# Group norm, quantized 1x1 convolution and residual on 8 cores: the stream's last eight units in halves, with squares in PSUM, and six units kept on chip instead of four

**Trace summary.** One profiled execution on the slowest core, in us unless ns is written; L12 is line 12 of the kernel. 1 busy time (PEld: TensorE's weight loads), 2 busy tenths in 40 slices (PEclk: granted clock), 3 DMA queues, 4 the chain that ended last, 5 costly groups with the idle time before them and its releaser, 6 DMA issues.

```text
span 943.9 us, 9594 instructions; the slowest of 8 cores (940.2 to 943.9 us)
## 1 busy us (share of the span) xinstructions
PE 634.4 (67%) x2185; PEld 362.5 (38%) x2185; DVE 757.0 (80%) x469; ACT 719.8 (76%) x1040; POOL 641.7 (68%) x527
## 2 busy tenths in 40 slices
PE   3877667677776777677777767766776777366660
PEld 2544444444444444444444444544444444100000
DVE  2888877788887788778777777988898888899990
ACT  2979778778887778778788869877787788588760
POOL 4988778788887888778788877887887888000000
PEclk9999999999999999999999999999999999655555
DMA  8999999999999999999999999999999999989998
GB/s 274 342 343 338 329 345 340 339 334 343 341 342 326 341 339 336 333 345 342 331 340 342 345 331 341 342 341 327 343 340 340 332 342 306 318 302 326 349 350 301
DMA packets 43989, 315.22 MB, mean 334 GB/s; under 512 B 5024, under 2 KB 5024, under 8 KB 6048
## 3 DMA queue, kind: packets, MB, share of 16 engines
q1 hardware_dynamic: 43776, 314.59, 97.9%
q10 hardware_dynamic: 160, 0.03, 0.0%
HBM read 281.05 MB, written 33.55 MB: 333 GB/s over the span
## 4 chain that ended last, share of the span: by engine, by line
SPq 52%; DMA 22%; DVE 11%; issue 6%; ACT 3%; PE 2%; POOL 2%; DVEq 0%; ACTq 0%; POOLq 0%
SPq L295 51%; DMA slots<-others 18%; DVE slots L562 7%; DMA slots<-own 5%; DVE levels L509 2%; POOL slots L350 2%; PE product L594 2%; ACT slots L400 1%; ACT levels L418 1%; DVE levels L553 1%; PE product L620 1%; DVE stats L525 0%; ACT product L397 0%; SPq L287 0%; DVE stats L471 0%
## 5 line engine op out<-in xcount | busy, mean ns | idle before, releaser
L350 POOL TENSOR_TENSOR slots<-slots 128x512 f32<-128x512 f32 x512 | 639.8, 1273 | 161.6 <-DMA slots<-others 129.8
L594 PE MATMUL product<-slots,levels 128*128 128x256 f32 x2048 | 567.1, 401 | 222.1 <-POOL slots L350 186.8
L509 DVE TENSOR_REDUCE levels<-slots 128x1 f32<-128x2048 f32 x224 | 508.7, 2283 | 147.7 <-ACT slots L400 146.7
L594 PEld LDWEIGHTS product<-slots,levels 128*128 128x128 f32 x2048 | 352.0, 191 | 436.8 <-issue 408.0
L400 ACT ACTIVATE slots<-slots,levels 128x2048 f32<-128x2048 f32 x224 | 448.6, 2003 | 21.3 <-ACT product L397 0.8
L397 ACT ACTIVATE product<-product 128x256 f32<-128x256 f32 x224 | 82.2, 367 | 137.2 <-PE product L594 135.6
L525 DVE TENSOR_REDUCE stats<-slots 128x1 f32<-128x2048 f32 x64 | 145.5, 2276 | 0.0
L418 ACT ACTIVATE levels<-slots,stats 128x1024 int16<-128x1024 f32 (+1 forms) x66 | 79.4, 1213 | 18.5 <-PE product L620 17.3
L620 PE MATMUL product<-levels,w_lhsT 128*128 128x512 bf16 x128 | 65.1, 608 | 37.3 <-DVE levels L553 37.2
L562 DVE SCALAR_TENSOR_TENSOR slots<-product,stats,slots 128x1024 f32<-128x1024 f32 (+1 forms) x66 | 82.2, 1246 | 1.2 <-PE product L620 0.9
L372 ACT ACTIVATE product<-slots,stats 128x2048 f32<-128x2048 f32 x32 | 62.5, 1954 | 0.5 <-ACT product L381 0.2
(11 more groups left out here) (61 smaller groups left out, 22.0 us busy)
## 6 DMA issues: line engine op xcount, KB each, us to landing
slots<-others SPq DMA_DIRECT2D x224, 1024.0 KB, 33.4
slots<-own SPq DMA_DIRECT2D x44, 1024.0 KB, 32.9
out<-slots SPq DMA_DIRECT2D x28, 1024.0 KB, 23.6
out<-slots SPq DMA_DIRECT2D x8, 512.0 KB, 3.6
slots<-weight ACTq DMA_DIRECT2D x2, 16.0 KB, 7.9
```

Of the source, the lines that this page charges most:

```text
L350: pool.tensor_tensor(folded[i % 2][:, to:to + ADDED], held(item)[:, a:a + ADDED], held(item)[:, b:b + ADDED], ALU.add).then_inc(pair_folde ...
L509: nc.vector.tensor_reduce(peaks[:, OWN_BATCHES + n:OWN_BATCHES + n + 1], held(item), AX_X, ALU.max).then_inc(reduced, 1)
L594: mm = pe.matmul(to, sums, folded[i % 2][:, at:at + FOLD], start=opens and at == 0, stop=closes and at + FOLD == PAIRS * ADDED)
```

**Timings so far.**

- time, median of 3 runs: 943.53 us (942.58 to 943.54)
- profiled execution's own time: 945.46 us
- its span, slowest core: 943.9 us (all cores 940.2 to 943.9)
- busy: PE, DVE, ACT, POOL: 634.4, 757.0, 719.8, 641.7 us
- read and written: 281.05 MB and 33.55 MB, 333 GB/s over the span
- chain that ended last: 52% in the wait of the loading queue at L295, 22% in transfers, 11% DVE

**Computes.**

```python
# x is (16, 64, 256, 256) float32, weight is (64, 64, 1, 1)
def _gn(v, G=32, eps=1e-5):
    B_, C_, H_, W_ = v.shape
    g = v.reshape(B_, G, C_ // G, H_, W_)
    m = jnp.mean(g, axis=(2, 3, 4), keepdims=True)
    s = jnp.var(g, axis=(2, 3, 4), keepdims=True)
    return ((g - m) / jnp.sqrt(s + eps)).reshape(v.shape)

def _act_quant(x):              # one scale for the whole tensor
    xc = jnp.clip(x, -8.0, 8.0)
    s = jnp.maximum(jnp.max(jnp.abs(xc)), 1e-8) / 127.0
    return jnp.clip(jnp.round(xc / s), -127.0, 127.0) * s

def _weight_quant(w):           # ternary, one scale for each output channel
    s = jnp.maximum(jnp.mean(jnp.abs(w), axis=(1, 2, 3), keepdims=True), 1e-8)
    return jnp.clip(jnp.round(w / s), -1.0, 1.0) * s

out = x + conv1x1(_act_quant(_gn(x)), _weight_quant(weight))
```

**Modification.** The stream's last eight units come as 16 halves of 128x1024 from an input of their own, two to a slot, each with its own load semaphore. For a half the mean is summed by a small reduction on VectorE from TensorE's sums (not by ScalarE), the squares go to one of two PSUM buffers instead of in place, so ScalarE's squares of half n wait for VectorE's reduction of half n-2, and the slot is free for the next load once the squares are made. KEPT goes from 4 to 6: six SPLIT units stay on chip, 10 are read again (5 early, 5 late), and the ring ends at 4 slots. The last two SPLIT units are loaded right behind the last whole stream unit (number 215), ahead of the halves, and the WHOLE units are spread from stream unit 149 on. The variances are closed in four parts (after units 141 and 181, after the WHOLE batch, and at the end) instead of two. The order in which VectorE works is set by the list `reductions`.

```diff
-KEPT = 4
-FOLD_SLOT_TURN = 2
-CLOSED_LATE = 6
+KEPT = 6
+FOLD_SLOT_TURN = 3
-WHOLE_FROM = 159
-STATS = 132
+WHOLE_FROM = 149
+CLOSED = (140, 180)
+HALF = UNIT // 2
+HALF_FOLD = FOLD // 2
+HALVED_UNITS = 8
+STATS = 136
...
+    UNITS = others.shape[0]
+    HALVES = halves.shape[0]
+    N = UNITS + HALVES
...
+    LAST = [("own", SPLIT, j) for j in range(UNITS_OF - 2, UNITS_OF)]
+    own_after.update({item: UNITS - 1 for item in LAST})
     items = []
-    for n in range(N):
+    for n in range(UNITS):
         items.append(("stream", n))
-        items += after.get(n, [])
+        items += [item for item, at in own_after.items() if at == n]
+    items += [("half", UNITS + m) for m in range(HALVES)]
...
+    whole_ended = own_after["own", WHOLE, UNITS_OF - 1] + 1
+    closings = [slice(0, CLOSED[0]), slice(CLOSED[0], CLOSED[1]), slice(N + WHOLE, N + WHOLE + 1),
+                slice(CLOSED[1], N + SPLIT + 1)]
+    product_after = {CLOSED[0] + 1: 0, CLOSED[1] + 1: 1, whole_ended + 3: 2}
+    sums_after = {whole_ended + 1: WHOLE, UNITS + 2: SPLIT}
+    peaks_after = {whole_ended + 2: WHOLE, UNITS + 3: SPLIT}
...
             reductions.append(("max", item))
             owed.append(("min", item))
         else:
+
+            if item[1] == UNITS - 1:
+                reductions += [("mean", UNITS), ("mean", UNITS + 1)]
+            elif UNITS < item[1] < N - 1:
+                reductions.append(("mean", item[1] + 1))
             reductions += [("squares", item)] + owed[:1]
             owed = owed[1:]
...
+                elif old is not None and old[0] == "half":
+
+                    sp.wait_ge(squared, squared_at[old])
                 elif old is not None:
 
                     sp.wait_ge(reduced, reduced_at[old])
...
-                for f in range(PAIRS):
+                for f in range(1 if item[0] == "half" else PAIRS):
...
+                if item[0] == "half":
+
+                    act.wait_ge(half_mean_ready, n - UNITS + 1)
+                    if n < UNITS + 2:
+
+                        act.wait_ge(squared, squared_at[own_squares_order[-1]])
+                    else:
+
+                        act.wait_ge(reduced, reduced_at["half", n - 2])
+                    nc.scalar.activation(half_squares[n % 2], held(item), ACT.Square, bias=neg_means[:, col],
+                                         accum_out=square_sums[:, col]).then_inc(squared, 1)
...
-                    nc.vector.tensor_reduce(peaks[:, OWN_BATCHES + n:OWN_BATCHES + n + 1], held(item), AX_X,
+                    nc.vector.tensor_reduce(peaks[:, n:n + 1], held(item) if n < UNITS else half_squares[n % 2], AX_X,
                                             ALU.max).then_inc(reduced, 1)
...
+                    if n in sums_after:
+                        own_sums(sums_after[n])
+                    if n in peaks_after:
+                        own_peaks(peaks_after[n])
+                    if n - 2 in product_after:
+                        k = product_after[n - 2]
+                        over_variances(k)
+                        if k < 2:
+                            to = COLS + k
+                            then(nc.vector.tensor_reduce(peaks[:, to:to + 1], peaks[:, closings[k]], AX_X, ALU.max))
+                elif what == "mean":
+                    n = item
+                    dve.wait_ge(item_summed, at_item["half", n] + 1)
+                    nc.vector.tensor_reduce(neg_means[:, n:n + 1], parts_ps[n % 2][:, 0:HALF_FOLD], AX_X,
+                                            ALU.add).then_inc(half_mean_ready, 1)
...
+            def over_variances(k):
+                at = closings[k]
+                dve.wait_ge(var_ready, k + 1)
+                for t in {2: (WHOLE,), 3: (SPLIT,)}.get(k, ()):
+                    own_at, col = slice(t, t + 1), slice(N + t, N + t + 1)
+                    nc.vector.tensor_scalar(var_eps[:, col], var_eps[:, col], shift_sq[:, own_at], None,
                                             ALU.subtract).then_inc(own_var_ready, 1)
...
+                    dve.wait_ge(own_var_ready, k - 1)
+                    then(nc.vector.reciprocal(recip_own[:, own_at], var_eps[:, col]))
+                    one(peaks[:, col], peaks[:, col], recip_own[:, own_at], None, ALU.mult)
```

More of the change, by code:

```diff
@@ L50, with preact_quant_conv_kernel @@
 CLIP = 8.0
-def preact_quant_conv_kernel(nc, own, others, weight, out):
+def preact_quant_conv_kernel(nc, own, others, halves, weight, out):
     OWN_BATCHES, UNITS_OF = own.shape[0], own.shape[1]
@@ L67, in preact_quant_conv_kernel, with side @@
     SPLIT, WHOLE = 0, 1
[L70 to L75, removed]
+    UNITS = others.shape[0]
+    HALVES = halves.shape[0]
+    N = UNITS + HALVES
+    own_after = {("own", t, j): first + max(j - 1, 0) * every
+                 for t, first, every in ((SPLIT, SPLIT_FROM, SPLIT_EVERY), (WHOLE, WHOLE_FROM, WHOLE_EVERY))
+                 for j in range(UNITS_OF)}
+    LAST = [("own", SPLIT, j) for j in range(UNITS_OF - 2, UNITS_OF)]
+    own_after.update({item: UNITS - 1 for item in LAST})
     items = []
-    for n in range(N):
+    for n in range(UNITS):
         items.append(("stream", n))
-        items += after.get(n, [])
+        items += [item for item, at in own_after.items() if at == n]
+    items += [("half", UNITS + m) for m in range(HALVES)]
     at_item = {item: i for i, item in enumerate(items)}
-    assert max(after) < SOON - 2 and SPLIT_FROM + (UNITS_OF - 2) * SPLIT_EVERY < WHOLE_FROM
+    assert HALVES % 2 == 0 and UNITS % 2 == 0
+    def side(item):
+        return item[1] % 2 if item[0] == "half" else 0
+    whole_ended = own_after["own", WHOLE, UNITS_OF - 1] + 1
[4 more added lines that the diff above has]
+    peaks_after = {whole_ended + 2: WHOLE, UNITS + 3: SPLIT}
+    assert SPLIT == 0 and WHOLE == 1 and list(product_after) == sorted(product_after) and whole_ended + 6 < UNITS
     squares = []
@@ L90, in preact_quant_conv_kernel @@
     squared_at = {item: n + 1 for n, item in enumerate(squares)}
+    own_squares_order = [item for item in squares if item[0] == "own"]
+    junk_used = dict(zip(own_squares_order[1:], own_squares_order))
+    rest_units = {SPLIT: UNITS_OF - len(LAST), WHOLE: UNITS_OF}
     reductions = []
@@ L102, in preact_quant_conv_kernel @@
     assert not owed
-    reduced_at = {item: n + 1 for n, (_, item) in enumerate(reductions)}
+    reduced_at = {item: n + 1 for n, item in enumerate(item for what, item in reductions if what != "mean")}
     turn = list(range(FOLD_SLOT))
-    slot_of, fill_of, emptied, fills = {}, {}, {}, [0] * SLOTS
+    slot_of, fill_of, emptied, fills = {}, {}, {}, [[0] * SLOTS for _ in range(2)]
     last_in = {}
     def place(item, s):
-        fills[s] += 1
-        slot_of[item], fill_of[item], emptied[item] = s, 16 * fills[s], last_in.get(s)
-        last_in[s] = item
+        fills[side(item)][s] += 1
+        slot_of[item], fill_of[item], old = s, 16 * fills[side(item)][s], last_in.get(s)
+        if item[0] == "half" and old[0] == "half":
+            old = ("half", old[1] - 1 + side(item))
+        emptied[item] = old
+        if item[0] != "half" or side(item):
+            last_in[s] = item
     for item in items:
-        s = turn.pop(0)
+        s = turn[0] if item[0] == "half" and side(item) == 0 else turn.pop(0)
         place(item, s)
+        if item[0] == "half" and side(item) == 0:
+            continue
         if not (item[0] == "own" and (item[1] == WHOLE or item[2] >= UNITS_OF - KEPT)):
@@ L153, in held @@
         def held(item):
+            if item[0] == "half":
+                return slots[:, slot_of[item], side(item) * HALF:(side(item) + 1) * HALF]
             return slots[:, slot_of[item], :]
@@ L178, in preact_quant_conv_kernel @@
         folded = [fold_room(PAIRS * ADDED) for b in range(2)]
[L181 to L184, removed]
+        OWN = slice(N, N + OWN_BATCHES)
+        COLS = N + OWN_BATCHES
+        LATE_COLS = closings[-1]
         neg_means = stage1(COLS)
         square_sums = stage1(COLS)
-        peaks = stage1(COLS + 1)
+        peaks = stage1(COLS + 2)
         var_eps = stage1(COLS)
-        recip_var = stage1(COLS)
         stats = carve(sb("stats", [P, STATS]))
@@ L192, in preact_quant_conv_kernel @@
                                            for _ in range(3))
[L193 removed]
+        neg_shift, neg_rest, own_max, own_min, shift_sq, std, recip_std, recip_own = (stats(OWN_BATCHES) for _ in range(8))
         affine, act_affine = (stats(2 * OWN_BATCHES).rearrange("p (k t) -> p k t", k=2) for _ in range(2))
@@ L196, in preact_quant_conv_kernel @@
         eps = stats(1)
+        neg_mean_half = stats(1)
+        neg_last = stats(1)
         amax = stats(6)
@@ L222, in preact_quant_conv_kernel @@
         squares_junk = product[:, 2:4, :].rearrange("p h f -> p (h f)")
+        half_squares = [product[:, 2 + b, :] for b in range(2)]
         filled = sem("filled")
@@ L234, in preact_quant_conv_kernel @@
```

(120 more changed lines are left out.)

67 lines of the change are left out of this document (39 added, 28 removed).

**Outcome.** The edit cost 1.0% of the run time.

| | before | after |
|---|---|---|
| median | 943.53 us (942.58 to 944.11) | 953.06 us (952.26 to 954.05) |
| ratio to before, 95% interval | | 1.0103, 1.0091 to 1.0115 |
| profiled execution's own time, its span | 945.46, 943.9 us | 952.26, 950.7 us |
| first scaling step of the output stage, 8 cores | 816.7 to 820.4, median 818.8 us | 825.4 to 826.4, median 825.9 us |
| read | 281.05 MB | 278.95 MB |

A forecast was written before the change was run, and what follows sets the result against it. Transfers bind the stream, but VectorE's queue sets the output stage's start, with a fixed time after it. Reductions ending 7.5 us later, closing 1 and hand-over 0.5 add 9.0 to 943.5: 952.5 us, range 947.5 to 956.5.

The forecast's parts named there:

- The saved reloads: Two reloads saved, about 6.2 us of transfer at 340 GB/s, lie where transfers have room; output stage to end stays fixed.
- The sum: All terms of the prediction added: +9.0 us on 943.5, giving 952.5 us.
- The wait for the second half's mean: VectorE idles until the second half is summed; put to end at about 784 us, from folds starting at 779.55.
- The queue behind this wait: VectorE's 13 unit-sized passes, fourteen means and the last own batch's sums and peaks: 38.6 us, ending the reductions at 822.8.
- The closing 1 us longer: After the last reduction, the closing gains the own batch's variance steps, about 1 us.
- The hand-over of the two PSUM buffers: Between ScalarE and VectorE, passing two PSUM buffers adds perhaps 0.5 us.
- The fixed part of a half's reduction: In VectorE's queue, sixteen half passes cost about 1.2 us each, 19.5 us together.
- The strongest way to the other side: VectorE keeps up with the halves, closing follows the last landing, saved transfers count: 938 us; chance of faster 0.09.
- The narrow ring: Experiments' forecast for the kernel before with six units kept: a ring of 4 costs a little, 944.5 to 948 us.

**Why the prediction was right.**

The change made the kernel 1.0% slower, 953.06 us against 943.53. Forecast were 952.5 us in a range of 947.5 to 956.5, slower with 0.87.

**Main cause.** The change moves the last two own units of the batch SPLIT right behind the last whole stream unit, and their maxima and minima are four VectorE passes of 2.28 us in the queue that ends the reading stage. With halves and four units kept the kernel took 1.0101 of the time before; with these two units moved back to their old places, and nothing else changed but a small step that adds up their means, 1.0012. That is 8.4 of the 9.5 us, give or take 1.8 by the two intervals. With the four passes cut to 64 columns in the changed kernel, 7.5 us came off.

**What hides in it.** VectorE took the means of the first two halves ahead of the last whole unit's squares and the two maxima, and stood idle for 5.56 and 1.13 us for them. With the means behind these passes 5.0 us came off (949.98 us beside a kernel before of 944.65). This is no second 5 us on top of the first cost: both edits together took off 10.0 us, not 12.5, since what fills the wait is just those maxima. With them cut short too, VectorE still waited 2.96 and 1.14 us for the two means.

**The saved reloads are worth nothing here.** The prediction held the time from the first scaling step to the end fixed. It was 124.3 us before, 124.3 after with two early reloads fewer, and 124.7 with the halves and all of the reloads, each on the slowest core; the medians over the cores are 123.3, 123.0 and 123.5. What moved was that step: 819.56 to 826.42 us in the two traces. From 780 to 815 us the transfers were 0.62 busy after, 0.90 before, so bytes were not what was short.

**The sum, term by term.** The wait for the second half's mean was put to end at about 784: it ended at 783.97. There is luck in this. The forecast read it from the third unit of a run of six folds that starts at 779.55 before, two folds of 1.25 us to a unit. Twelve folds, six units, follow that run, so the eighth unit from the end, whose place the first two halves take, is the second of the run, folded by 784.57; with 1.13 us for the sums and 0.29 for the mean the wait would end at about 786, an estimate. In the traces of the five other kernels with halves it ended at 785.5 to 786.6.

The queue behind this wait was put at 38.6 us (which from 784 gives 822.6, not the 822.8 that was written): it took 36.8 (783.89 to 820.66), as consecutive reductions overlap by about 0.09 us each, 1.13 us from start to start for one of 1.22. The closing 1 us longer: 1.55, and 2.15 on the five cores with a closing of 6.36. The hand-over of the two PSUM buffers 0.5 us: the starts of the last halves' reductions lie 1.38 and 1.53 us apart in turn, 0.12 us a half over the 1.33 of a mean and a reduction back to back, so about 1.5 us for twelve halves, inside the 36.8.

The sum was 9.0, for 9.5 in the medians; between the two profiled executions it is 6.9 (5.3 for the last reduction, 1.55 for the closing). So the queue and the hand-over, 8.0 in the sum against 5.3, were put 2.7 us too long and the closing about 0.5 too short. The rest of the 9.5 is no term of the sum: the profiled execution of before lay 1.9 us above its median and that of after 0.8 below. That these two differences make up for the terms put too long is luck; the mechanism, and the order of its terms, are what the runs bear out.

The fixed part of a half's reduction, at 1.2 us for half of a 2.28 us pass, was confirmed: 1221 ns for 1024 columns from PSUM. The Trainium skill, page "VectorE: DVE Perf Modes", section on the TRN2 errata, gives (N+151)/0.96 ns for a float32 two-operand add of N elements, measured there at 512 and 2048 (691 and 2291 ns); by it an estimate is 1224 ns at 1024 and 291 at 128. The trace agrees for one-operand reductions within 1% at 1024 and 2048 (1221 ns from PSUM, 2283 from SBUF), and lies 2.4% below at 128 (284 from PSUM).

**The strongest way to the other side** was that VectorE keeps up with the halves, with 938 us. It did not: it was busy for 4.18 to 5.00 us of every 5 from 790 to 810, and its last reduction ended 5.3 us later than before. Even with both costs taken the kernel only reached the time of before (0.9997), so the 938 us are not there to be had by these edits.

**What was expected of the experiments and missed.** The narrow ring (the slots in which the stream turns, 6 at the end before and 4 after) was taken to cost little in any form. In the kernel before, with whole units and six kept, it cost 0.60% (950.84 us), from GpSimd's waits of up to 3.5 us for loads that wait for a free slot. In the changed kernel it costs nothing, as VectorE's queue is longer than the ring's delay: 1.0101 with 6 ring slots for the halves, 1.0103 with 4, and VectorE waits at most 0.38 and 0.31 us behind the two means. Whether the halves alone would make a ring of 4 free was not tried, as the own units' place was not changed with six units kept.

**What to carry to other kernels.**

Before bytes are saved, look whether the transfers are what ends the stage: here they were 0.62 busy ahead of a stage whose length was fixed, and only the engine queue that starts it counted. Work brought behind the last arrivals is paid in full if an engine already lags them, so put the passes that have their data early ahead of waits, and never a wait for a later item ahead of work that is ready. Two costs that fill each other's gap must be taken together to be priced.

**What the runs showed of the hardware beyond the forecast.**

TensorE's clock falls in the middle of the stage, and its matmuls with it, because VectorE holds it up. TensorE's timeline, after:

```profile
781.02 1.13 PE L682 MATMUL product<-slots,stats 128*128 128x128 f32 x8
...
794.32 2.05 PE L682 MATMUL product<-slots,stats 128*128 128x128 f32 x8 [8.06 <-DVE levels L596]
```

Eight matmuls of 128 columns took 1.13 us at 781.02, at a granted clock of 1.00, and 2.05 us at 794.32 at 0.50 (1.2 of 2.4 GHz), behind 8.06 us in which TensorE had waited for a mean from VectorE. Here it cost nothing that can be seen: from 790 us on VectorE waits at most 0.17 us for TensorE's sums. With six units kept in the kernel before, TensorE idled behind GpSimd's waits for loads; its granted clock was 0.53 from 800 to 810 us, and a unit's sums took 3.75 us instead of 2.4, those of the last unit on the path.
